# A grouped whitening with a channel gate: smaller first-stage transfers, a rewritten chain from covariance to gate, and later quads

**Trace summary.** How to read it: one execution, slowest core, us unless ns; L and a number is a source line. 1 busy time by engine, 2 the same in 40 slices (tenths; PEclk the granted TensorE clock), 3 DMA queues, 4 the chain that set the end, 5 groups by cost and what they waited for, 6 DMA issues and landing times.

```text
span 738.7 us, 11780 instructions
## 1 busy us (share of the span) xinstructions
PE 574.8 (78%) x4613; PEld 416.6 (56%) x4613; DVE 422.3 (57%) x505; ACT 378.6 (51%) x831; POOL 0.7 (0%) x6
## 2 busy tenths in 40 slices
PE   0386768787768981999999999999999799987200
PEld 0386768787768971656666566655665455533000
DVE  3888988989989977444444444444444344432100
ACT  3888888888888950344444444444444333332000
POOL 0000000000000000000000000000000000000000
PEclk9998999999999995899999999999999999999655
DMA  9999999999999996489999999999999999999998
GB/s 339 409 408 409 409 410 410 409 410 410 410 410 383 360 420 268 162 346 418 426 427 427 429 427 429 428 428 427 427 419 414 427 414 428 429 431 418 402 423 345
DMA packets 62060, 295.96 MB, mean 401 GB/s; under 512 B 4360, under 2 KB 14672, under 8 KB 47824
## 3 DMA queue, kind: packets, MB, share of 16 engines
q1 hardware_dynamic: 61664, 295.45, 98.1%
q10 hardware_dynamic: 368, 0.14, 0.1%
HBM read 192.81 MB, written 102.76 MB: 400 GB/s over the span
## 4 chain that ended last, share of the span: by engine, by line
PE 38%; DMA 30%; SPq 8%; ACT 8%; DVE 7%; issue 2%; ACTq 0%; DVEq 0%
PE ps L812 29%; DMA chunks<-in_x_dram 14%; DMA out_dram<-tiles 14%; SPq L315 7%; ACT tiles L411 6%; PE ps L845 5%; DVE tiles L527 4%; PE ps L832 2%; ACT tiles L425 2%; DMA tiles<-in_x_dram 2%; DVE small L614 1%; DVE tiles L536 1%; SPq L341 0%; DVE small L612 0%; SPq L336 0%
## 5 line engine op out<-in xcount | busy, mean ns | idle before, releaser
L719 PE MATMUL ps<-tiles 128*128 128x128 f16 x3136 | 192.9, 228 | 71.1 <-DVE tiles L527 68.2
L719 PEld LDWEIGHTS ps<-tiles 128*128 128x128 f16 x3136 | 190.1, 103 | 74.1 <-issue 74.0
L527 DVE TENSOR_TENSOR tiles<-chunks,tiles 128x3136 f16<-128x3136 f32 x56 | 189.9, 3425 | 25.0 <-ACT tiles L411 25.0
L411 ACT ACTIVATE tiles<-chunks 128x784 f16<-128x784 f32 x224 | 188.7, 845 | 29.9 <-DMA chunks<-in_x_dram 25.9
L812 PE MATMUL ps<-tiles,weights 128*128 128x448 f32 x448 | 175.8, 544 | 0.0
L812 PE MATMUL ps<-tiles,small 128*128 128x448 f32 x336 | 135.3, 555 | 17.1 <-DMA tiles<-in_x_dram 17.1
L450 ACT ACTIVATE tiles<-ps,bias 128x448 f32<-128x448 f32 x112 | 71.0, 634 | 123.3 <-PE ps L812 123.3
L812 PEld LDWEIGHTS ps<-tiles,weights 128*128 128x128 f32 x448 | 83.6, 192 | 72.5 <-issue 72.5
L676 DVE TENSOR_SCALAR tiles<-ps,bias 128x448 f32<-128x448 f32 x112 | 76.6, 684 | 78.5 <-PE ps L812 78.5
L450 ACT ACTIVATE tiles<-ps,small 128x448 f32<-128x448 f32 x84 | 53.3, 634 | 108.1 <-PE ps L812 108.1
L812 PEld LDWEIGHTS ps<-tiles,small 128*128 128x128 f32 x336 | 63.2, 194 | 78.4 <-issue 55.6
(11 more groups left out here) (104 smaller groups left out, 63.0 us busy)
## 6 DMA issues: line engine op xcount, KB each, us to landing
chunks<-in_x_dram SPq DMA_DIRECT2D x124, 784.0 KB, 14.7
tiles<-in_x_dram SPq DMA_DIRECT2D x56, 1568.0 KB, 11.2
out_dram<-tiles SPq DMA_DIRECT2D x55, 1568.0 KB, 14.5
out_dram<-chunks SPq DMA_DIRECT2D x8, 1568.0 KB, 19.1
chunks<-in_x_dram SPq DMA_DIRECT2D x4, 528.0 KB, 9.9
chunks<-in_x_dram SPq DMA_DIRECT2D x4, 256.0 KB, 6.2
out_dram<-tiles SPq DMA_DIRECT2D x2, 448.0 KB, 2.6
out_dram<-tiles SPq DMA_DIRECT2D x1, 672.0 KB, 3.0
```

Of the source, the lines that this page charges most:

```text
L411: nc.scalar.activation(hi[s][:, c], chunk_kw[:, slot, c % CH], ACT.Identity, accum_out=sums[:, bass.ds(i * (2 * GS) + (s * GS + c), 1)]).t ...
L527: nc.vector.tensor_tensor(lo[s][:, c:c + LO_C], chunk_kw[:, slot, u * LO_C:(u + 1) * LO_C], hi[s][:, c:c + LO_C], ALU.subtract).then_inc(l ...
L719: last = nc.tensor.matmul(cov[s], parts[:, s, k, :], parts[:, s, k, :], start=(k == 0), stop=(k == JB - 1))
```

**Timings so far.**

| what | value |
|---|---|
| median of three runs | 739.55 us (738.79 to 741.59) |
| the profiled execution's own time | 740.49 us |
| its span | 738.7 us |
| busy share of the span: PE, DVE, ACT | 78%, 57%, 51% |
| bytes moved, mean rate | 295.96 MB, 401 GB/s |
| rate from 40 to 200 us (first stage) | 409 GB/s |
| rate from 360 to 400 us (second stage) | 427 GB/s |
| last matmul to the span's end | 687.55 to 738.7 us |

**Computes.**

```python
m = mean(x, axis=(0, 2, 3))
T = (x - m) by group: (16, 16, 32*56*56)
cov = einsum('gin,gjn->gij', T, T) / N
L = cholesky((1 - 0.001) * cov + 0.001 * eye)
w = inv(L) @ T, back to the shape of x
y = relu6(einsum('rc,bc->br', w_guide, mean(w, axis=(2, 3))))
y = einsum('cr,br->bc', w_fuse, y)
out = w + relu6((y - bn_mean) * rsqrt(bn_var + 1e-5) * bn_gamma + bn_beta)[:, :, None, None]
```

**Patch.**

- A first-stage transfer carries 4 channels in place of 8; the kept groups' first parts come in two channel halves.
- The last group has parts of 76, 60, 36 and 24 blocks in place of 98, 66 and 32.
- The means' term of the covariance is formed on VectorE with one row per group, and the matrix reaches its place by 16 matmuls without a copy and a transpose. The means of the pictures go to ScalarE.
- The scale of the batch normalisation is folded into `w_fuse` at the start and its shift is put into the gate's sum ahead of time. The mixed and kept weights are formed after tile 0.
- Quads run beside tiles 4 to 52 in place of 0 to 48; kept stores come after tile 52's.

```diff
-    ENDS = [[0, JB // 2, JB], [0, JB // 2, JB - 32, JB]]
+    ENDS = [[0, JB // 2, JB], [0, 76, 136, 172, JB]]
+    QUANTA = [[2, 2], [2, 1, 1, 1]]
...
             def load_chunk(slot, first_channel):
-                for q in range(Q):
-                    sp.dma_start(chunk_at[q:P:Q, slot],
-                                 x_quarter[q][:, bass.ds(first_channel, CH), :]).then_inc(x_landed[slot], 16)
+                for u in range(LOS):
+                    for q in range(Q):
+                        sp.dma_start(chunk_at[q:P:Q, slot, u * LO_C:(u + 1) * LO_C],
+                                     x_quarter[q][:, bass.ds(first_channel + u * LO_C, LO_C), :]
+                                     ).then_inc(x_landed[slot][u], 16)
...
-                    for q in range(Q):
-                        sp.dma_start(kept_at[q:P:Q, g, :, j0:j1],
-                                     x_quarter[q][:, KEPT + g * GS:KEPT + (g + 1) * GS, j0:j1]
-                                     ).then_inc(kept_landed[g][e], 16)
+                    for u in range(QUANTA[g][e]):
+                        c0, c1 = u * GS // QUANTA[g][e], (u + 1) * GS // QUANTA[g][e]
+                        for q in range(Q):
+                            sp.dma_start(kept_at[q:P:Q, g, c0:c1, j0:j1],
+                                         x_quarter[q][:, KEPT + g * GS + c0:KEPT + g * GS + c1, j0:j1]
+                                         ).then_inc(kept_landed[g][e][u], 16)
...
+            KEPT_AFTER = QUAD0 + QUADS
+            for n in range(T - TS + 1, KEPT_AFTER):
+                store_tile(n)
             sp.wait_ge(quad_taken, QUADS * HALVES)
             for g in range(HALVES):
                 for q in range(Q):
                     sp.dma_start(out_quarter[q][:, KEPT + g * GS:KEPT + (g + 1) * GS, :],
                                  kept_at[q:P:Q, g]).then_inc(kept_stored, 16)
-            for n in range(T - TS + 1, T):
+            for n in range(KEPT_AFTER, T):
                 store_tile(n)
...
-                    if c % CH == 0:
-                        wait_alone(act, x_landed[slot], i * (16 * Q) + 16 * Q)
+                    if c % LO_C == 0:
+                        wait_alone(act, x_landed[slot][c % CH // LO_C], i * (16 * Q) + 16 * Q)
                     nc.scalar.activation(hi[s][:, c], chunk_kw[:, slot, c % CH], ACT.Identity,
                                          accum_out=sums[:, bass.ds(i * (2 * GS) + (s * GS + c), 1)]).then_inc(hi_ready, 1)
...
+
+
+            dve.wait_ge(fuse_turned, 1)
+            step(nc.vector.tensor_copy(fuse_T, ps[0:R, SETUP, 128:128 + C]))
+            dve.sem_inc(fuse_ready, 1)
             step(nc.vector.memset(aug, 0.0))
             flat_aug = aug.rearrange("p a b -> p (a b)")
             diagonal = flat_aug[:, 0:GS * 2 * GS:2 * GS + 1]
...
-            for e in range(last):
+            split_kept(1, 0)
+            step(nc.vector.tensor_tensor(accumulated(0, 0), accumulated(0, 0), accumulated(0, 1), ALU.add))
+            for e in range(1, last):
                 split_kept(1, e)
-            dve.wait_ge(kept_summed, part_index(1, 0))
-            take_last_moments(GH - 1, 0)
+                if e == 1:
+                    dve.wait_ge(kept_summed, part_index(1, 0))
+                    take_last_moments(GH - 1, 0)
+                step(nc.vector.tensor_tensor(accumulated(1, 0), accumulated(1, 0), accumulated(1, e), ALU.add))
             split_kept(1, last)
...
+            step(nc.vector.tensor_reduce(accumulated(1, last), kept_at[:, 1, :, ENDS[1][last] * JW:], AX.X, ALU.add))
+            nc.vector.tensor_tensor(accumulated(1, 0), accumulated(1, 0), accumulated(1, last),
+                                    ALU.add).then_inc(sums_complete, 1)
             dve.wait_ge(kept_summed, KEPT_PARTS)
             take_last_moments(GH - 1, 1)
...
+            dve.wait_ge(totals_ready, 1)
+            step(nc.vector.tensor_tensor(own_totals, ps[0:G, TOTALS, 0:C].rearrange("p (g c) -> p g c", g=G),
+                                         ident[0:G, 0:G].unsqueeze(2).to_broadcast([G, G, GS]), ALU.mult))
+            step(nc.vector.tensor_reduce(totals, own_totals.rearrange("p g c -> p c g"), AX.X, ALU.add))
+            cross = outer.rearrange("p (a b) -> p a b", a=GS)
+            step(nc.vector.scalar_tensor_tensor(out=cross, in0=totals.unsqueeze(2).to_broadcast([G, GS, GS]),
+                                                scalar=SCALE / N, in1=totals.unsqueeze(1).to_broadcast([G, GS, GS]),
+                                                op0=ALU.mult, op1=ALU.mult))
+            step(nc.vector.tensor_scalar(outer[:, 0:GS * GS:GS + 1], outer[:, 0:GS * GS:GS + 1], SHRINK, None,
+                                         ALU.subtract))
 
             dve.wait_ge(matrix_ready, 1)
-            step(nc.vector.tensor_copy(aug[:, :, 0:GS], ps[0:G, MATRIX, 0:GS * GS].rearrange("p (a b) -> p a b", a=GS)))
-            step(nc.vector.tensor_scalar(diagonal, diagonal, SHRINK, None, ALU.add))
+            step(nc.vector.scalar_tensor_tensor(out=aug[:, :, 0:GS],
+                                                in0=ps[0:G, MATRIX, 0:GS * GS].rearrange("p (a b) -> p a b", a=GS),
+                                                scalar=SCALE, in1=cross, op0=ALU.mult, op1=ALU.subtract))
...
-            step(*[nc.vector.tensor_scalar(gate[:, h, :], at_gate[:, h * B:(h + 1) * B], bn[:, 0, h:h + 1],
-                                           bn_scale[:, h:h + 1], ALU.subtract, ALU.mult) for h in range(HALVES)])
-            step(*[nc.vector.tensor_scalar(gate[:, h, :], gate[:, h, :], bn[:, 3, h:h + 1], 0.0, ALU.add, ALU.max)
-                   for h in range(HALVES)])
-            step(*[nc.vector.tensor_scalar(bias[:, h, :], gate[:, h, :], 6.0, pooled[:, h, B:B + 1], ALU.min, ALU.subtract)
-                   for h in range(HALVES)])
-            dve.sem_inc(bias_ready, 1)
-
-            dve.wait_ge(kept_spread, 1)
-            step(nc.vector.tensor_tensor(spread_pixels[:, :, :].rearrange("p g (i w) -> p (g i) w", w=PX),
-                                         at_kept.unsqueeze(2).to_broadcast([P, HALVES * GS, PX]),
-                                         same_pixel[:, :].unsqueeze(1).to_broadcast([P, HALVES * GS, PX]), ALU.mult))
-            nc.vector.tensor_copy(bias_rows, bias[:, 1, :].unsqueeze(2).to_broadcast([P, B, Q])
-                                  ).then_inc(bias_rows_ready, 1)
-            nc.vector.tensor_copy(pick_mixed, ident[:, 0:REST].unsqueeze(2).to_broadcast([P, REST, Q])
-                                  ).then_inc(bias_rows_ready, 1)
+            step(nc.vector.tensor_scalar(gate, at_gate, 0.0, 6.0, ALU.max, ALU.min))
+            nc.vector.tensor_tensor(bias[:, :, :], gate, pooled[:, :, B:B + 1].to_broadcast([P, HALVES, B]),
+                                    ALU.subtract).then_inc(bias_ready, 1)
+            dve.wait_ge(bias_ready, 1)
...
+            def spread_kept_weights():
+
+                nc.vector.tensor_copy(bias_rows, bias[:, 1, :].unsqueeze(2).to_broadcast([P, B, Q])
+                                      ).then_inc(bias_rows_ready, 1)
+                nc.vector.tensor_copy(pick_mixed, ident[:, 0:REST].unsqueeze(2).to_broadcast([P, REST, Q])
+                                      ).then_inc(bias_rows_ready, 1)
+                dve.wait_ge(kept_spread, 1)
+                step(nc.vector.tensor_tensor(spread_pixels[:, :, :].rearrange("p g (i w) -> p (g i) w", w=PX),
+                                             at_kept.unsqueeze(2).to_broadcast([P, HALVES * GS, PX]),
+                                             same_pixel[:, :].unsqueeze(1).to_broadcast([P, HALVES * GS, PX]), ALU.mult),
+                     nc.vector.tensor_tensor(paired.rearrange("p (t g i) -> p t g i", t=TYPES, g=2),
+                                             ps[:, MIXED, 0:REST].rearrange("p (t g i) -> p t g i", t=TYPES, g=2),
+                                             same_half.unsqueeze(1).unsqueeze(3).to_broadcast([P, TYPES, 2, GS]),
+                                             ALU.mult))
+                step(nc.vector.tensor_tensor(mixed_weights.rearrange("p t (c w) -> p (t c) w", w=Q),
+                                             paired.unsqueeze(2).to_broadcast([P, REST, Q]),
+                                             same_lane[:, :].unsqueeze(1).to_broadcast([P, REST, Q]), ALU.mult))
+
...
+                    spread_kept_weights()
+                if n == 1:
+                    take_kept_bias()
+                if QUAD0 < n <= QUAD0 + QUADS:
+                    take_quad(n - QUAD0 - 1)
...
-                for e in range(len(ENDS[g]) - 1 - g):
+                for e in range(len(ENDS[g]) - 1):
                     sum_part(g, e)
 
+
             pe.wait_ge(consts_ready, 1)
-            pe.wait_ge(hi_ready, (G - HALVES + KEPT_PARTS) * GS)
-            pe.wait_ge(sums_complete, HALVES)
-            for h in range(HALVES):
```

(195 more changed lines are left out.)

49 lines of the change are left out of this document (11 added, 38 removed).

**Forecast.** Transfers were taken to bound both stages, with time to win where little moves; a first store 10 us earlier and 3 us from early tiles gave 739.5 - 13 + 1.5, about 728 us, 80% between 721 and 735 us.

**Outcome.** Change in run time: -0.96%.

The changed kernel takes 733.38 us (median of five runs, 732.91 to 734.74) against 739.55 us before, a median of five as well. The ratio is 0.9904, with a 95% interval of 0.9887 to 0.9921: faster by about 1%, a little over half of what was forecast. The profiled execution of the kernel before took 740.49 us, 0.9 us above its median, so that differences between the two traces come out a little larger than between the medians. The profiled span went from 738.7 to 731.6 us.

A forecast was written before the change was run, and what follows sets the result against it.

The forecast's parts named there:

- ScalarE gains 2 us from smaller transfers, less an extra part: End of first stage: ScalarE starts about 4 us earlier on the kept groups, an extra part costs about 2 us; 2 us gained.
- From ScalarE's end to the elimination 5 us: From ScalarE's last split to the first reciprocal: copy, transposes and wait go, 6 us in place of 11.2 us; 5 us gained.
- The folded normalisation, the halves of the weights and the spreads put off, 3 us: From first reciprocal to bias: folding, weight halves and later mixed weights save about 2 us, VectorE's spreads before tile 0 one more.
- Faster early tiles without quads, 3 us: Start of second stage: the first four tiles follow each other faster, winning 3 us of the 10.5 us lost after 300 us.
- The end doesn't change: End of the kernel: no change in time, as finished tiles wait there for the queue.
- Shorter rows of the last group cost 1.5 us: Last group of the first stage: rows of 384 to 1216 bytes cost an estimated 1.5 us more.
- The rival of the queue: First stage: half transfers taking SyncE 1.1 us each outlast a group's transfers, adding 27 us to some 755 us; slower given 0.05.

**Why the prediction was right in its direction and sized the gain at nearly double.**

The main cause of the gain is a shorter chain between the stages. The kernel is bound by transfers, and their queue idles from the last tile loaded ahead to the first store; that store comes 5.84 us earlier (297.75 for 303.59 us) and the kernel takes 6.2 us less (733.38 for 739.55 us). With 4.4 us of copies put into the chain of the changed kernel the store came 5.18 us later and the kernel took 738.17 us, 4.8 us more by the medians and 5.6 us by the ratios to the kernel before.

With the rewritten chain and the late quads (the kept groups' steps between the tiles), but the old transfers and parts, the kernel took 734.38 us with the first store at 299.87 us; the late quads alone left it at 739.07 us and 303.43 us. So the rewritten chain makes the larger part, some 4.7 us by the medians and 3.6 us by the first store. The transfers and parts together make 2.1 us by the first store and 1.0 us by the medians, which is not clear of the noise. No run has the rewritten chain with the quads of before, so what the late quads add beside the new chain is not shown.

- **The forecast** was 728 us, within 721 to 735 us; measured were 733.38 us. What bounds the kernel, the place of the gain and its sign held. Two terms were too large: the first store was to come 10 us earlier and came 5.84 us earlier, and the 3 us from early tiles without quads hardly came. The end, which was to stay as it was, lost 1.2 us in the traces. The time lies within the range, but near its slow end.
- **ScalarE gains 2 us from smaller transfers, less an extra part: wrong, 0.17 us.** It did start on the kept groups 3.75 us earlier (230.04 for 233.79 us). But the extra part cost 3.1 us of ScalarE's work in place of the 2 us estimated (36.6 for 33.6 us busy), and its waits grew by 0.5 us, most of it one wait of 0.7 us for data. The Trainium skill, "Perfetto Trace Analysis", section DMA Optimizations, says that splitting transfers may let some of them start sooner; the trace agrees in that ScalarE's work on the kept groups began sooner. What was overlooked is that ScalarE's end alone doesn't set the chain: with the old parts and small transfers ScalarE ended at 265.72 us, while TensorE's last products ended at 272.33 us. With the old transfers and four parts ScalarE ended at 270.12 us and the products at 272.98 us, close behind. Small transfers bring the data sooner, four parts let TensorE keep up, and only with both did the products end at 270.67 us, 3.0 us sooner than with neither (273.65 us).
- **From ScalarE's end to the elimination 5 us, by a rewritten chain without a copy, transposes and a wait of the last products: 5.1 us (6.08 for 11.17 us), in part by luck.** With the old transfers and parts this stretch took 8.56 us, so the rewritten chain itself saved 2.6 us; the other half came from the transfers and parts, which were counted elsewhere. From the last products to the first reciprocal, where the copy and the transposes lay, only 0.53 us were saved. The products themselves ended 4.73 us earlier. In the kernel before the last 32 of them stood behind the means and totals on TensorE, which waited for VectorE's sums; with that order gone, but the old transfers and parts, the products ended 1.75 us earlier. The smaller transfers and the four parts, the last of 24 blocks for 32, brought the other 2.98 us.
- **The folded normalisation, the halves of the weights and the spreads put off, 3 us: mis-sized, 0.75 us.** The bias came 1.7 us sooner after the first reciprocal, but it does not release the first tile. ScalarE's first piece waits for TensorE, whose first product on a tile starts at 292.37 and releases ScalarE at 294.33 us, when the bias has been ready since 292.96 us. With the gate's clamp done five times in place of once the bias came 0.95 us later, and the store stayed at 297.67 us. Before, too, VectorE's first piece waited 0.74 us for TensorE behind the spreads, so that putting them off could win nothing. Only what lies ahead of the tile's first product on TensorE counted: from the first spread of the factors to the pooled product 1.17 us pass in place of 1.89 us, as the products for the mixed and kept weights no longer stand between.
- **Faster early tiles without quads, 3 us: wrong.** With the late quads alone the ratio was 0.9990 (0.9978 to 1.0002). Its trace won 1.5 us of the queue's time from 290 to 345 us. In the changed kernel the second load is issued at 313.88 us, 10.6 us after the first, against 11.1 us before: on one queue it stands behind the next tile's store and behind the end of its own slot's store.
- **The end doesn't change: wrong by about 1.2 us in the traces.** Over the last 50 us the kernel before moved 389 GB/s in its one trace, and the seven kernels with late quads and late kept stores 375 to 379 GB/s. By these traces what the late quads win early is about lost again. Which part of the order of the last stores costs it stays open.
- **Shorter rows of the last group cost 1.5 us: the rate fell, but it cost the queue nothing.** The stretch from 245 to 262 us fell from 361 to 343 GB/s, 0.7 us of transfers; from 255 to 260 us it moved 290 for 322 GB/s. It goes with the four parts and not with the halved transfers: with four parts alone the stretch moved 352 GB/s, with the halved transfers alone 367 GB/s. The time did not add to the sum, as the queue runs idle before the first store in any case: the loads ahead are done by about 290 us in both kernels, the store comes at 297.75 us.
- **The rival of the queue** did not come: an issue of half the bytes still took 0.60 to 0.86 us, but 16 of them, at most 13.8 us, fit into a group's 15.7 us, and the first stage stayed at 409 GB/s.

Adding up: against 427 GB/s 20.4 us were lost between 290 and 330 us before and 14.2 us after, 6.2 us won. The end took back 1.2 us. The spans differ by 7.1 us, so some 2 us more lie in the second stage between, where the kernel after moved 428 GB/s from 400 to 650 us and the one before 425 GB/s; why is not shown, and the profiled execution before was 0.9 us slower than its median.

**What to carry to other kernels.**

Where transfers bound a kernel, look for the stretch in which nothing moves and follow the chain to the first transfer after it; shorten only what releases that chain, and read each saving against the engine that arrives last. A chain at the end of a stream has several engines close behind each other: the data's arrival, ScalarE's split and TensorE's products had to be moved together here, and a step taken from an engine that was waiting anyway (the gate's VectorE operations) was worth nothing. Faster consumers refill a queue only if its program order lets the next load go out. Work that is put off past the start of a stage can come back at the end (some 1.2 us in the traces here), so the end needs its own term.

**What the runs showed of the hardware that was not expected.**

TensorE idles for 13.3 us through the elimination, and its granted clock is 0.50 when the first tile comes. Windows of the kernel after:

```profile
292.37:293.37 1.00, 1.00 (x3) 0.59 (x3) 0.45 (x2) 0.00 (x0) 0.00 (x0) 0.50 0.00 0
...
296.37:297.37 1.00, 1.00 (x4) 0.53 (x3) 0.15 (x1) 0.28 (x1) 0.00 (x0) 0.80 0.00 0
297.37:298.37 1.00, 1.00 (x4) 0.47 (x3) 0.53 (x1) 0.36 (x1) 0.00 (x0) 1.00 0.00 0
```

The 0.80 is the mean of a window in which the clock rose. The first tile's products take 7.69 us and the second's 5.53 us: 2.2 us of the low clock lie on the path to the first tile's stores. Before the change it was 2.1 us (7.53 and 5.43 us). The Trainium skill, "TensorE: Matmul & The Clock Gate", Part 1, names two levels, 1.2 and 2.4 GHz; the 0.50 and the 1.00 of these rows agree.

How much of the first tile falls into the low clock differs from kernel to kernel. With the transfers and parts of before the clock was 0.50 for some 2.5 us of it, with the halved transfers and the old parts for some 5.5 us; the second tile took 5.53 us in both. The first tile in these two:

```profile
295.24 6.93 PE L857 MATMUL ps<-tiles,weights 128*128 128x448 f32 x14
```

```profile
293.92 8.41 PE L859 MATMUL ps<-tiles,weights 128*128 128x448 f32 x14
```

From the first product to the first store 4.63 and 5.55 us passed, so up to 0.9 us between the first stores of two kernels can go with the clock and not with the change.

A copy of 16 x 256 within SBUF took VectorE 0.31 us (4.38 us for 14), one from PSUM of the same size 0.41 us.
